# Scale and shift of the third layer's normalization moved from VectorE to GpSimd

### Which function is being tuned?

```python
def _layernorm(x, axis=-1, eps=1e-05):
    m = jnp.mean(x, axis=axis, keepdims=True)
    v = jnp.var(x, axis=axis, keepdims=True)
    return (x - m) / jnp.sqrt(v + eps)

# third layer
h = jnp.maximum(_layernorm(x, axis=-1), 0.0)
adj = adj + jnp.eye(n)
d_inv_sqrt = 1.0 / jnp.sqrt(jnp.sum(adj, axis=2))
adj_norm = adj * d_inv_sqrt[:, :, None] * d_inv_sqrt[:, None, :]
x = x + (adj_norm @ (h @ theta) + bias)
```

### What was edited?

On DVE, `scale2` keeps the reciprocal alone. POOL waits for it and makes RSD, NRSD (= RS * -DINV) and NMD for all four graphs of the chunk with one operation each, in its own step s for chunk s - 1, between `scale_u` and `residual2` of chunk s. DVE makes NDINV = -DINV (128x64) once.

```diff
--- before.py
+++ after.py
@@ -78,6 +78,7 @@
         S = sb("S", [P, GRAPHS])
         DINV = sb("DINV", [P, GRAPHS])
         DSQ = sb("DSQ", [P, GRAPHS])
+        NDINV = sb("NDINV", [P, GRAPHS])
         MASK = sb("MASK", [P, GRAPHS])
 
 
@@ -119,6 +120,7 @@
         ST = slots("ST", [P, NB, 6]); MV = slots("MV", [P, NB, 2])
         SD = slots("SD", [P, NB]); RS = slots("RS", [P, NB]); NM = slots("NM", [P, NB])
         RSD = slots("RSD", [P, NB]); NMD = slots("NMD", [P, NB])
+        NRSD = slots("NRSD", [P, NB])
 
 
 
@@ -467,6 +469,15 @@
             scale_u(1, 1, 0)
             residual2(1, 1, 0)
 
+            pool.wait_ge(dinv_ready, 2)
+
+            def scale2(n, c, k):
+                pool.wait_ge(ln[2].rstd, n + 1)
+                nc.gpsimd.tensor_tensor(RSD[c][:], RS[c][:], DINV[:, bass.ds(n * NB, NB)], ALU.mult)
+                nc.gpsimd.tensor_tensor(NRSD[c][:], RS[c][:], NDINV[:, bass.ds(n * NB, NB)], ALU.mult).then_inc(ln[2].scale, 1)
+                pool.wait_ge(ln[2].scale, n + 1)
+                nc.gpsimd.tensor_tensor(NMD[c][:], MV[c][:, :, 0], NRSD[c][:], ALU.mult).then_inc(ln[2].scaled, 1)
+
             def add_bias2(n, c, k):
                 pool.wait_ge(ln[2].h, n + 1)
                 nc.gpsimd.tensor_tensor(chunk(X, n), chunk(X, n), rows4(BIAS2R), ALU.add).then_inc(bias_added, 1)
@@ -480,6 +491,8 @@
             def step3(r, q):
                 if (r, q) not in ((0, 0), (0, 1)):
                     on(scale_u, r, q, 0)
+                on(scale2, r, q, 1)
+                if (r, q) not in ((0, 0), (0, 1)):
                     on(residual2, r, q, 0)
                 on(add_bias2, r, q, 1)
                 on(add_diagonal, r, q, 2)
@@ -815,16 +828,6 @@
 
             def scale2(n, c, k):
                 norm_rstd(ln[2], n, c)
-                dve.wait_ge(ln[2].rstd, n + 1)
-                for b in range(NB):
-                    g = n * NB + b
-                    ins = nc.vector.tensor_scalar(RSD[c][:, b:b + 1], RS[c][:, b:b + 1], DINV[:, g:g + 1], None, ALU.mult)
-                ins.then_inc(ln[2].scale, 1)
-                dve.wait_ge(ln[2].scale, n + 1)
-                for b in range(NB):
-                    ins = nc.vector.tensor_scalar(NMD[c][:, b:b + 1], MV[c][:, b, 0:1], RSD[c][:, b:b + 1], -1.0,
-                                                  ALU.mult, ALU.mult)
-                ins.then_inc(ln[2].scaled, 1)
 
             dve.wait_ge(rowsum, CHUNKS)
             nc.vector.tensor_scalar(DINV[:], S[:], 1.0, None, ALU.add).then_inc(deg_ready, 1)
@@ -845,6 +848,7 @@
                 pair(ITERS - 1, k)
             dve.wait_ge(beta_added, CHUNKS + SLOTS)
             dve.wait_ge(dinv_ready, 1)
+            nc.vector.tensor_scalar(NDINV[:], DINV[:], -1.0, None, ALU.mult).then_inc(dinv_ready, 1)
             dve.wait_ge(setup_step, 7)
             stats2(0, 0, 0)
             pair(ITERS - 1, BODY - 2)
```

### What did one profiled run look like?

The page is one execution under the profiler, slowest core; times in us unless marked ns, Lnnn a source line. Parts: engine busy times, 40 slices in busy tenths (PEclk is TensorE's granted clock), DMA queues, the critical chain, the costliest instruction groups (busy, mean ns, idle before and its releaser), DMA issues.

```text
span 2677.1 us, 76382 instructions
## 1 busy us (share of the span) xinstructions
PE 2560.2 (96%) x19585; PEld 2348.7 (88%) x19585; DVE 2598.0 (97%) x10403; ACT 2591.1 (97%) x16835; POOL 2563.4 (96%) x7329
## 2 busy tenths in 40 slices
PE   6899999999999999999999999999999999999977
PEld 4679999999999999999999999999999999999965
DVE  7879999999999999999999999999999999999998
ACT  5889999999999999999999999999999999999976
POOL 4799999999999999999999999999999999999975
PEclk9999999999999999999999999999999999999989
DMA  4410000000000000000000000000000000000012
GB/s 115 108 23 4 7 7 7 4 7 7 7 7 4 7 7 7 7 5 7 7 7 4 7 7 7 7 4 7 7 7 6 5 7 7 7 4 22 2 36 75
DMA packets 77830, 39.30 MB, mean 15 GB/s; under 512 B 28624, under 2 KB 77392, under 8 KB 77392
## 3 DMA queue, kind: packets, MB, share of 16 engines
q1 hardware_dynamic: 77392, 34.43, 4.9%
HBM read 23.93 MB, written 10.49 MB: 13 GB/s over the span
## 4 chain that ended last, share of the span: by engine, by line
ACT 88%; DVE 5%; issue 3%; PE 2%; POOL 1%; DMA 0%; SPq 0%; DVEq 0%; POOLq 0%; ACTq 0%
ACT JUNK L567 71%; ACT ARENA L553 11%; ACT STD L559 4%; ACT ARENA L499 1%; PE PS L900 1%; DVE ST L632 1%; DVE ARENA L781 1%; DVE X L861 1%; DVE X L875 0%; DVE MV L638 0%; POOL ARENA L402 0%; DVE NM L648 0%; DVE ARENA L685 0%; PE PS L947 0%; PE PS L948 0%
## 5 line engine op out<-in xcount | busy, mean ns | idle before, releaser
L402 POOL TENSOR_SCALAR ARENA<-NA,PB 128x128 f32<-128x128 f32 x6656 | 2305.9, 365 | 0.1
L781 DVE SCALAR_TENSOR_TENSOR ARENA<-PS,W,ARENA 128x128 f32<-128x128 f32 x8064 | 2135.1, 338 | 0.1
L567 ACT ACTIVATE JUNK<-PS 128x128 bf16<-128x128 f32 x7168 | 1973.4, 532 | 1.5 <-PE PS L988 1.5
L567 ACT ACTIVATION_READ_ACCUMULATOR JUNK<-PS 128x1 f32 x7168 | 1929.4, 464 | 0.0
L988 PE MATMUL PS<-NW2C,ARENA 128*128 128x128 f32 x13312 | 1820.1, 275 | 0.0
L988 PEld LDWEIGHTS PS<-NW2C,ARENA 128*128 128x128 f32 x13312 | 1736.8, 192 | 32.4
L982 PE MATMUL PS<-AROWS,SEL 128*128 128x512 bf16 x2048 | 782.4, 382 | 43.7 <-DVE ARENA L781 0.8
L553 ACT ACTIVATE ARENA<-NA,PB 128x128 f32<-128x128 f32 x1536 | 761.8, 705 | 3.3 <-POOL ARENA L366 3.3
L988 PEld LDWEIGHTS PS<-W2C,ARENA 128*128 128x128 f32 x3072 | 498.7, 191 | 30.5 <-ACT ARENA L553 0.3
L988 PE MATMUL PS<-W2C,ARENA 128*128 128x128 f32 x3072 | 508.4, 274 | 0.0
L982 PEld LDWEIGHTS PS<-AROWS,SEL 128*128 128x128 bf16 x2048 | 200.4, 98 | 140.5 <-DVE ARENA L781 139.2
(11 more groups left out here) (100 smaller groups left out, 781.9 us busy)
## 6 DMA issues: line engine op xcount, KB each, us to landing
ARENA<-in_adj SPq DMA_DIRECT2D x32, 256.0 KB, 4.1
a_scratch<-ARENA SPq DMA_DIRECT2D x16, 384.0 KB, 3.5
AROWS<-a_scratch SPq DMA_DIRECT2D x64, 96.0 KB, 2.1
X<-in_x SPq DMA_DIRECT2D x16, 256.0 KB, 4.1
ADJS<-in_adj SPq DMA_DIRECT2D x64, 64.0 KB, 1.8
out_x<-X SPq DMA_DIRECT2D x16, 256.0 KB, 2.4
W<-in_L_gnn_W SPq DMA_DIRECT2D x4, 64.0 KB, 3.1
B0R<-in_L_gnn_b SPq DMA_DIRECT2D x1, 64.0 KB, 4.6
```

Of the source, the lines that this page charges most:

```text
L402: ins = nc.gpsimd.tensor_scalar(HID[:, slot(k), u, :], NA[:, g // GPG * P:g // GPG * P + P], PB[:, j:j + 1], -BIG, ALU.min, ALU.max)
L567: ins = nc.scalar.activation(JUNK[:, b % (BANKS // 2), u, :], PS[:, b, u * P:u * P + P], ACT.Square, accum_out=VAR[:, slot(k) * UG + i, 2:3])
L781: ins = nc.vector.scalar_tensor_tensor(out=part, in0=z, scalar=W[:, pslot(k), w:w + 1], in1=part, op0=ALU.mult, op1=ALU.add)
```

### How fast was the old version?

| | |
|---|---|
| time, median of three runs | 2679.56 us (2679.37 to 2680.2) |
| the profiled execution | 2679.11 us, span 2677.1 us |
| last stage | from about 2560 us to the end of the span |
| 2600 to 2620 us of the span, busy: DVE | 19.37 us of 20 |
| the same: PE, ACT, POOL | 17.13, 15.63, 15.37 us |
| POOL's wait ahead of the bias addition (line 472), 2590 to 2655 us | 14.3 us in ten |
| mean time of the eight small DVE operations (lines 821 and 825) | 207 ns each |

### Did it help?

The kernel needs nearly the same time, 0.19% less.

With POOL making scale and shift the kernel takes 2674.55 us (median of 20 runs, 2673.84 to 2675.43), against 2679.35 us for the kernel before (20 runs, same chip). The ratio is 0.9981, 95% interval 0.9975 to 0.9987: 4.8 us, or 0.19%, less. The profiled execution has a span of 2673.5 us, 3.6 us under that of before. Another 0.3 us lies outside the spans: the time is 2.0 us longer than the span before (2679.11 and 2677.1 us) and 1.7 us longer after (2675.23 and 2673.5 us). Why the change takes away these 0.3 us stays open.

The account below looks back on a forecast made before the run. DVE bounds the last stage before, POOL after, at about 6.1 us a step. Ten steps gain 4.4 us, the first two chunks about 1 us, NDINV costs about 0.2 us: about 5 us, 2674.6 us, range 2671.5 to 2677.5 us.

Parts of the forecast that it names:

- POOL becomes the bound at about 6.1 us a step: Last stage: POOL's loop through scale, ACT's activations, bias addition and U * gamma closes at about 6.1 us, gaining 0.35 to 0.5 us.
- the bound of ACT and PE: Last stage: ACT's own order with PE allows a step of 5.93 us, the distance of two steps DVE did not hold.
- Ten steps gain 4.4 us: Last stage, 2590 to 2655 us: about ten steps bound by DVE gain 0.35 to 0.5 us each, 4.4 us in all.
- The first two chunks wait directly for the eight operations: Start of the last stage: three operations on POOL are shorter than the eight on DVE, gaining about 1 us.
- the sum: Whole kernel: 4.4 us from ten steps, about 1 us from two chunks, about 0.2 us lost to NDINV: about 5 us gained.
- The strongest way to a slower kernel: POOL's small operations or handovers take about 0.5 us each: loop 7.0 us, some 7 us more over 13 steps, 2686 us.
- The chances: Whole kernel: faster by over 0.2% 0.43, within 0.2% 0.53, slower 0.04.

Follow-up runs that it names:

- the second profile of the change: The changed kernel unaltered, timed and profiled once more beside the kernel before on one chip: 2674.59 us against 2679.64 us, ratio 0.9981.

### Why was the prediction right, and where a step of it missed?

**The main cause.** The change gains because DVE was the bound of the last stage and lost 1.1 us of work in each step; it gains no more than that because the scale now stands in a loop of POOL. The twelve steps from the fourth to the sixteenth chunk went from 77.48 to 72.75 us, 4.73 us, beside a measured gain of 4.8 us. With the eight operations left on DVE beside POOL's three, those steps took 77.49 us and the time was that of the kernel before within the interval (ratio 0.9997, 0.9987 to 1.0006). The rest of the gain and of the losses, each under 1.2 us, nearly cancel.

**POOL becomes the bound at about 6.1 us a step: right.** The step is 6.07 us. The terms were sized well: three operations with the wait between them take 0.62 us (2610.09 to 2610.71), 0.65 us had been said, and from ACT's start to the bias addition 1.72 us pass (2604.68 to 2606.40), 1.71 us had been said. With the scale put ahead of U * gamma in POOL's order, and nothing else changed, the step fell to 5.93 us and the twelve steps took 71.21 us instead of 72.75 us. That is also the bound of ACT and PE that the prediction gave.

**Ten steps gain 4.4 us: right, slightly low.** From the sixth bias addition to the last, ten steps took 65.41 us and now 60.60 us, 4.81 us less. Nine of them take 6.07 to 6.09 us, and the last one takes 5.93 us, since there is no further U * gamma behind which its scale would wait.

**"The first two chunks wait directly for the eight operations": the step that missed.** It was sized at 1 us, and 0.4 us of it remains at the third bias addition (18.60 us behind the last weights of the middle stage instead of 19.03 us). Its first half is there: the first bias addition comes 0.49 us earlier after the end of the middle stage, and the second chunk's step is 5.61 us instead of 6.06 us. Then it is given back: the next step is 6.89 us instead of 6.38 us. ACT's activations of the third chunk stand behind those of the fourth layer's first chunk, and these hang on the first chunk's residual addition on DVE, which starts at 2567.14 us before and 2567.15 us after. In both profiles ACT starts that group at 2571.47 us and the third chunk's at 2573.02 us. ACT's timeline before:

```profile
2571.47 1.65 ACT L499 ACTIVATE ARENA<-X,NM,RS 128x128 f32<-128x128 f32 x4 [0.18 <-DVE NM L648]
2573.02 1.63 ACT L499 ACTIVATE ARENA<-X,NMD,RSD 128x128 f32<-128x128 f32 x4
```

and after:

```profile
2571.47 1.65 ACT L512 ACTIVATE ARENA<-X,NM,RS 128x128 f32<-128x128 f32 x4 [0.38 <-DVE NM L661]
2573.02 1.64 ACT L512 ACTIVATE ARENA<-X,NMD,RSD 128x128 f32<-128x128 f32 x4
```

In these two profiles the 0.4 us that is kept only makes up for a middle stage that ended 0.44 us later. The additional DVE operation for NDINV stands there (at 2554.02 us) and took 0.19 us, 0.2 us had been said; in the second profile of the change the middle stage ended at 2555.88 us, 0.18 us later than before.

**What the sum did not hold.** The step to the fourth chunk is 7.37 us in the first profile of the change and 6.24 us in that of before, 1.13 us lost. This is the granted clock: it is at its lower level of 1.2 GHz from the pause between the stages on, and rises to 2.4 GHz in the middle of this step, at 2577.7 us here and at 2575.3 us before. It had also fallen later here: PE's last product of the middle stage ended at 2552.3 us here and at 2552.0 us before, and the clock fell at 2557.2 us here and at 2554.9 us before, so it was low for 20.5 us in both. A late rise comes without the change too: in a second profile the kernel before had it 14.8 us after the stage's first product, where it had been 13.1 us, and a step of 7.11 us. In the changed kernel PE pauses for 0.45 us ahead of the rise, and in the kernel before it doesn't. With that pause filled by a product that nobody reads, the rise came after 14.8 us too and the step took 7.09 us. These two profiles have the rise at the same place, so they compare the early steps fairly, though on two chips: from the last weights of the middle stage to the fourth bias addition they took 26.13 us before and 25.70 us with the change, 0.43 us less. The spread of the rise is the likely reason why the two first profiled times differ by only 3.9 us (the spans by 3.6 us) and the medians by 4.8 us; no run shows it for the medians.

**The strongest way to a slower kernel** was that POOL's small operations or the handovers take 0.5 us each. They take 0.20 us, and POOL never waited for DVE's reciprocal once the steps were regular.

**The chances.** 5 us had been forecast, on the edge of 0.2%; 0.19% was measured, with an interval (0.13% to 0.25%) that reaches over that edge. That the sum came within 0.2 us of the measured gain is partly luck: the ten steps gained 0.4 us more than had been said and the first chunks about 0.6 us less, 0.3 us of the measured gain lies outside the span, in no term of the sum, and the profiled execution gave some back where the sum had nothing (1.13 us by the later clock, 0.44 us in the middle stage).

### What carries over to other kernels?

- When work leaves the engine that is the bound, look for the loop that it enters. Here the step could have gone from 6.54 us to 5.93 us by the order of ACT and PE, and went to 6.07 us, because the moved work stood behind an operation of POOL, U * gamma, whose result no other engine takes. Put first in the order, it gave the rest: the step took 5.93 us.
- Fewer operations on the same engine are not the same as the same fewer operations elsewhere: three small operations on DVE, each with two inputs from SBUF, made the kernel slower than eight with one column and a scalar each, since POOL was working beside them (2678.2 us against 2673.7 us).
- A gain at the start of a pipeline is kept only if every chain that meets it starts earlier too.

### What did the runs show of the hardware?

- A DVE operation on 128x4 with two SBUF inputs took 0.16 us in the last step, where POOL stood idle, and 1.24 us when a POOL operation of 1.27 us had begun 0.04 us earlier. The same is seen once in the kernel before: DVE's last sum of the middle stage, 128x128 with two SBUF inputs, took 1.00 us while POOL worked, and 0.29 us in the kernel after.
- POOL's two-input operations take 0.20 us for 128x4 and 1.27 us for 128x512, so by an estimate from these two sizes each further column costs about 2 ns, and four graphs in one operation hardly more than one.
- PE's clock rose between 13.1 and 15.4 us after the first product of the last stage, at different times for the same kernel too (13.1 and 14.8 us), and each microsecond of it made one step about 0.5 us longer (6.24 and 7.11 us for that kernel). The Trainium skill, TensorE: Matmul & The Clock Gate, section "What's actually happening", says of the number of slow matmuls ahead of the rise that it is "run-variable" for one kernel; these profiles agree.
- The kernel before took 2679.4 and 2679.6 us in two comparisons, 2673.7 us in a third, on another chip, and 2674.0 us in a single run on one more. The last stage was not shorter there (122.3 us from the last weights of the middle stage to the end of the span in the second profile, against 121.4 us in the first), the stages before it were: the last weights came at 2549.4 to 2550.2 us instead of 2555.7 to 2556.1 us. Why stays open.
